# Expert layers: gathers issued ahead in GpSimd's program, value tables off VectorE

**Trace summary.** How to read it: one execution, slowest core, us unless ns; L and a number is a source line. 1 busy time by engine, 2 the same in 40 slices (tenths; PEclk the granted TensorE clock), 3 DMA queues, 4 the chain that set the end, 5 groups by cost and what they waited for, 6 DMA issues and landing times.

```text
span 1837.9 us, 27818 instructions
## 1 busy us (share of the span) xinstructions
PE 1569.6 (85%) x9882; PEld 1188.7 (65%) x9890; DVE 1058.8 (58%) x2954; ACT 905.9 (49%) x2034; POOL 390.2 (21%) x488
## 2 busy tenths in 40 slices
PE   7999957999499999999677799999998787885566
PEld 5677637999366767676437576677764676774444
DVE  7767743121566666676577555555555633115887
ACT  4888822332166666666368355555553012223366
POOL 1000012222233232333320100000001024443734
PEclk9999988999699999999888899999999899997889
DMA  5000048996300000000000200000001368883001
GB/s 164 2 1 2 1 138 327 332 326 222 112 7 7 7 7 7 7 1 1 1 1 1 87 7 7 6 7 7 1 1 58 124 196 260 276 274 105 1 12 35
DMA packets 57496, 143.92 MB, mean 78 GB/s; under 512 B 8208, under 2 KB 35088, under 8 KB 51088
## 3 DMA queue, kind: packets, MB, share of 16 engines
q1 hardware_dynamic: 49296, 123.80, 19.8%
q0 software_dynamic: 5952, 16.26, 2.5%
q10 hardware_dynamic: 2112, 2.10, 0.4%
HBM read 127.72 MB, written 14.42 MB: 77 GB/s over the span
## 4 chain that ended last, share of the span: by engine, by line
PE 64%; DVE 16%; ACT 6%; DMA 5%; issue 4%; POOL 3%; POOLq 1%; SPq 0%; DVEq 0%; ACTq 0%
PE bank L1425 8%; PE bank L1479 7%; PE bank L947 6%; PE bank L1492 6%; PE bank L997 5%; PE bank L1466 5%; PE bank L1429 5%; DMA e2a<-normed_h,e2a 4%; PE bank L1409 3%; PE bank L669 3%; PE bank L1831 2%; PE bank L685 2%; PE bank L700 2%; ACT p1f L1547 1%; PE bank L2044 1%
## 5 line engine op out<-in xcount | busy, mean ns | idle before, releaser
L1676 DVE TENSOR_REDUCE small<-bank 128x1 f32<-128x512 f32 x128 | 82.5, 686 | 108.8 <-PE bank L1479 108.8
L1016 ACT ACTIVATE e2a<-bank,WB 128x128 f32<-128x128 f32 x156 | 44.5, 368 | 194.0 <-PE bank L997 144.9
L1672 DVE CUSTOM_DVE_ANT_0 p1f<-bank,p1f 128x512 f32<-128x512 f32 x128 | 83.2, 687 | 81.0 <-PE bank L1479 81.0
L1550 ACT ACTIVATE p2f<-bank,small 128x512 f32<-128x512 f32 x128 | 86.8, 682 | 86.2 <-DVE small L1676 86.2
L741 ACT ACTIVATE l<-l,small 128x256 f32<-128x256 f32 x256 | 108.9, 502 | 32.5 <-DVE small L807 32.2
L1547 ACT ACTIVATE p1f<-p1f,small 128x512 f32<-128x512 f32 x128 | 91.2, 714 | 67.5 <-DVE small L1672 67.1
L399 POOL TENSOR_SCALAR rs<-mv 128x4 f32<-128x4 f32 x16 | 3.6, 225 | 567.2 <-DVEq L229 551.6
L807 DVE CUSTOM_DVE_ANT_0 l<-bank,small 128x256 f32<-128x256 f32 x256 | 90.8, 420 | 13.4 <-PE bank L685 12.5
L1425 PE MATMUL bank<-WA,HT 128*128 128x256 f32 x384 | 93.4, 387 | 4.9 <-DVE p1f L1617 4.9
L1561 ACT ACTIVATE p2f<-bank 128x512 f32<-128x512 f32 x128 | 75.1, 598 | 40.6 <-PE bank L1466 39.1
L1016 ACT ACTIVATE e0a<-bank,WB 128x128 f32<-128x128 f32 x128 | 36.5, 368 | 96.4 <-PE bank L997 96.4
(11 more groups left out here) (414 smaller groups left out, 3817.7 us busy)
## 6 DMA issues: line engine op xcount, KB each, us to landing
WB<-in_L2pack SPq DMA_DIRECT2D x39, 514.0 KB
WB<-in_L2pack SPq DMA_DIRECT2D x39, 512.0 KB
WB<-in_L0pack SPq DMA_DIRECT2D x16, 1028.0 KB
WB<-in_L0pack SPq DMA_DIRECT2D x16, 1024.0 KB
e0a<-in_L0pack SPq DMA_DIRECT2D x7, 1028.0 KB
e0a<-in_L0pack SPq DMA_DIRECT2D x7, 1024.0 KB
e2a<-given_y SPq DMA_DIRECT2D x8, 512.0 KB, 5.6
WB<-in_ctx ACTq DMA_DIRECT2D x4, 512.0 KB
```

The source lines that it names most:

```text
L1550: ins = a.e.activation(P, k.bank(x), ACT.Exp, bias=self.mx[:, m:m + 1], accum_out=self.sm[:, m:m + 1])
```

**Old kernel.**

| | before |
|---|---|
| median of 3 executions | 1836.48 us (1834.88 to 1841.38) |
| the profiled execution: time, span | 1839.67 us, 1837.9 us |
| TensorE busy | 1569.6 us, 85% |
| VectorE busy | 1058.8 us, 58% |
| ScalarE busy | 905.9 us, 49% |
| GpSimd busy | 390.2 us, 21% |
| DMA traffic | 143.92 MB, mean 78 GB/s |

**Reference program.**

```python
# L0
router_probs = softmax(x_flat @ gate_w)
expert_idx = argmax(router_probs)
for e in range(8):
    h = gelu(x_flat @ w1[e] + b1[e], approximate=False)
    y = h @ w2[e] + b2[e]
    out = out + where(expert_idx == e, expert_w, 0.0)[:, None] * y
# L2
vals, idx = top_k(softmax((x @ Wg + bg) / 5.0), 2)
gates = mask / (sum(mask) + 1e-9)        # mask: vals at idx
y = sum over e of gates[e] * (gelu(x @ W1[e] + b1[e]) @ W2[e] + b2[e])
```

**Modification.** GpSimd's program issues five gathers ahead of its loop in place of three, and in turn i the gather of block i+5 in place of i+3, ahead of the scatter of block i. The wait on the transposes of the block that had the buffer before stands in `gather` now. The two halves of `values` are made by GpSimd (`tensor_tensor`) and ScalarE (`activation` with Copy, behind the table load for Gelu), both released by a new flag `parted`; TensorE waits for both before the list's matmuls.

```diff
--- before.py
+++ after.py
@@ -894,6 +894,7 @@
         nq = self.nq = nf // 4
         self.logits, self.counted, self.exped = f("e_logits", 1), f("e_counted", 1), f("e_exped", 1)
         self.lt, self.ltc = f("turned", 4), f("pt", 4)
+        self.parted, self.valued, self.laned = f("e_parted", 1), f("e_valued", 1), f("e_laned", 1)
         self.seated, self.listed, self.named = f("e_seated", n // 8), f("e_listed", 1), f("e_named", 2)
         self.routing = f("e_routing", 3)
         self.xt_t, self.xt_d = f("e_xt_t", nt), f("e_xt_d", nt)
@@ -930,6 +931,8 @@
     def slots_pe(self, t):
 
 
+        t.wait_ge(self.valued, 1)
+        t.wait_ge(self.laned, 1)
         for n in range(self.n):
             if n % 8 == 0:
                 t.wait_ge(self.seated, n // 8 + 1)
@@ -1005,6 +1008,8 @@
         a.wait_ge(self.routing, self.SHIFTED)
         a.e.activation(self.E, self.E, ACT.Exp).then_inc(self.exped.sem, 1)
         a.e.activation(self.first_gelu, k.nhalf[:, 0:1], ACT.Gelu)
+        a.wait_ge(self.parted, 1)
+        a.e.activation(self.values[:, :, 1, :], self.inblk, ACT.Copy, scale=self.pid).then_inc(self.laned.sem, 1)
         for i in range(self.nt):
             w, g = self.w[i % self.nwb], self.gb[i % 2]
             a.wait_ge(self.dn, i - 1)
@@ -1107,10 +1112,8 @@
         v.chain(e.tensor_scalar(blk, self.posf, -63.5, 1.0 / 128, ALU.add, ALU.mult))
         v.chain(e.tensor_scalar(blk, blk, MAGIC, MAGIC, ALU.add, ALU.subtract))
         e.tensor_tensor(self.inblk, blk.rearrange("p (n o) -> p n o", o=1).to_broadcast([128, n, nt]),
-                        k.iota[:, 0:nt].rearrange("p (o b) -> p o b", o=1).to_broadcast([128, n, nt]), ALU.is_equal)
+                        k.iota[:, 0:nt].rearrange("p (o b) -> p o b", o=1).to_broadcast([128, n, nt]), ALU.is_equal).then_inc(self.parted.sem, 1)
         v.chain(e.scalar_tensor_tensor(out=seat, in0=blk, scalar=-128.0, in1=self.posf, op0=ALU.mult, op1=ALU.add))
-        e.tensor_tensor(self.values[:, :, 0, :], self.inblk, k.iota[:, 1:n + 1].rearrange("p (n o) -> p n o", o=1).to_broadcast([128, n, nt]), ALU.mult)
-        e.tensor_scalar(self.values[:, :, 1, :], self.inblk, self.pid, None, ALU.mult)
         for i in range(n):
             ins = e.tensor_scalar(self.onehot[:, i, :], self.lanes, seat[:, i:i + 1], None, ALU.is_equal)
             if i % 8 == 7:
@@ -1194,20 +1197,23 @@
         k, n = self.k, self.n
         self.fence.pass_(g, "po")
         self.norm.po(g)
+        g.wait_ge(self.parted, 1)
+        g.e.tensor_tensor(self.values[:, :, 0, :], self.inblk, k.iota[:, 1:n + 1].rearrange("p (n o) -> p n o", o=1).to_broadcast([128, n, self.nt]),
+                          ALU.mult).then_inc(self.valued.sem, 1)
         g.wait_ge(self.named, 1)
         g.wait_ge(self.stored, 4)
-        for i in range(3):
+        for i in range(5):
             self.gather(g, i)
         g.wait_ge(self.named, 2)
         for i in range(self.nt):
-            if i + 3 < self.nt:
-                g.wait_ge(self.xt_t, i + 1)
-                self.gather(g, i + 3)
+            if i + 5 < self.nt:
+                self.gather(g, i + 5)
             g.wait_ge(self.yc, i + 1)
             g.e.indirect_dma_start(out=self.y, out_offset=bass.IndirectOffsetOnAxis(ap=self.place[:, i:i + 1], axis=0),
                                    in_=self.ys[i % 3], in_offset=None).then_inc(self.ay[i % 3].sem, 16)
 
     def gather(self, g, i):
+        g.wait_ge(self.xt_t, i - 2)
         g.e.indirect_dma_start(out=self.xs[i % 3], out_offset=None, in_=self.h,
                                in_offset=bass.IndirectOffsetOnAxis(ap=self.source[:, i:i + 1], axis=0)).then_inc(self.ax[i % 3].sem, 16)
 
```

**Outcome.** The kernel after takes 1805.91 us (median of 4 executions, 1802.05 to 1808.81), the kernel before beside it 1836.85 us (1834.88 to 1841.38).

What follows compares the result with a forecast made beforehand. The prediction took TensorE, waiting for gathered rows in the second expert layer, as the bound, with DMA traffic capping the gain. Loop 18 us plus slot lists 2.5 us, 20.5 us off 1836.5, gave 1816 us, range 1806 to 1828.

Steps and rivals of the forecast that it cites:

- the size of this term: Second expert layer's block loop: earlier gathers win 18 of the 25.3 us that TensorE waits on gathered rows.
- 2.5 us for the value tables: Slot lists of both expert layers: taking two tables off VectorE ahead of the one-hots saves 2.5 us.
- one period of lead was too short: Second expert layer: transposes start 5.7 us after their gather's issue, while a block takes 4.7 us.
- The forecast of about 12 us of lead: Second expert layer: gathers issued three blocks before use get about 12 us of lead against 5.7.
- 25.3 us as all that the loop could give: Second expert layer: TensorE waits 25.3 us on gathered rows, most of what it lacks.
- a DMA share of 91.5%: Second expert layer: the same bytes in 158 us raise the DMA engines' busy share from 79% to 91.5%, capping the gain.
- waits for weights: Second expert layer: with traffic so dense, some waits for weights replace gather waits, so only 18 us are won.
- 3.2 us were forecast: Slot list: GpSimd makes its table of 1,248 elements in an estimated 3.2 us, inside VectorE's 5.29 us of one-hots.
- The prediction's way to the slow side: One-hots hold GpSimd off, list matmuls come 3 us later, weight loads cancel the loop's gain: about 1840 us; slower 0.03.
- The place of the gain: Gain mostly in the second expert layer's loop, 18 us, the rest in the slot lists, 2.5 us.
- the wait that ends: Second expert layer: TensorE's waits on gathered rows, 25.3 us, of which 18 us are won.
- The sum of 20.5 us: Whole kernel: 18 us from the second expert layer's loop plus 2.5 us from the slot lists.

**Why the prediction was wrong.**

**The main cause.** The kernel became 31 us faster because the indirect gathers in the second expert layer go out early enough. With the early gathers alone the kernel took 1803.8 us against 1839.7 us before; with the moved value tables alone it took 1838.7 us. In the profiles the block loop of that layer shrank from 178.9 to 143.7 us, 35.2 us. The first expert layer, whose blocks take 7.2 us, never waited for a gather inside its loop and gained nothing. The step of the prediction that failed is the size of this term, 18 us where it was 35.2 us; a smaller one, 2.5 us for the value tables, measured nothing.

**What the loop was bound by.** The prediction said that one period of lead was too short, which holds, and took the waits named in the trace as the price. But the loop was paced by a ring. Timeline of the kernel before:

```profile
1564.18 1.89 PE L947 MATMUL bank<-WB,e2a 128*128 128x256 f32 x8
...
1566.21 0.43 DVE L1164 TENSOR_TENSOR e2a<-bank,HT 128x256 f32<-128x256 f32 x1 [1.41 <-PE bank L947]
1566.92 0.99 POOL L1207 DMA_INDIRECT given_y<-e2a  x1 [2.12 <-DVE e2a L1164]
1568.21 0.97 POOL L1211 DMA_INDIRECT e2a<-normed_h,e2a  x1 [0.30 <-issue]
...
1573.25 0.44 PE L982 MATMUL bank<-ident,e2a 128*128 128x128 f32 x2 [0.79 <-DMA e2a<-normed_h,e2a]
1573.53 1.89 PE L947 MATMUL bank<-WB,e2a 128*128 128x256 f32 x8
```

The down matmuls of block i end at 1566.07. The result is copied and scattered, and only behind this scatter does GpSimd issue the gather of block i+4, at 1568.21 (2.1 us). The gather has landed and is transposed from 1573.25 on (5.0 us), and the down matmuls of block i+2 behind it end at 1575.42 (2.2 us). Together 9.35 us for two blocks, 4.68 us each, beside the 4.71 us that the loop's length gives. At the 19 places of the loop where the transposes waited for a gather it was 3.8 to 6.1 us from its issue to them, 5.4 us in the middle, so the ring is not equally long each time. TensorE by itself needs only 3.73 us. With one gather more ahead the same ring spans three blocks, 3.1 us each, and 3.5 us each even with the slowest gather, which is under 3.73 us; so with four ahead the kernel already took 1804.2 us, and five is more than needed. Timeline of the kernel after:

```profile
1563.23 0.38 PE L985 MATMUL bank<-ident,e2a 128*128 128x128 f32 x2
...
1563.89 0.97 POOL L1217 DMA_INDIRECT e2a<-normed_h,e2a  x1 [0.44 <-issue]
...
1566.97 0.38 PE L985 MATMUL bank<-ident,e2a 128*128 128x128 f32 x2
...
1570.70 0.38 PE L985 MATMUL bank<-ident,e2a 128*128 128x128 f32 x2
...
1574.43 0.38 PE L985 MATMUL bank<-ident,e2a 128*128 128x128 f32 x2
```

A pair of transposes every 3.73 us, and the gather at 1563.89 is for the pair at 1574.43, 10.5 us ahead. The forecast of about 12 us of lead, three blocks, was right in kind and a little long: three blocks of 3.73 us are 11.2 us, and the gather goes out 0.7 us behind the start of the transposes that free its buffer.

**The size of the loop's term, too small twice.** The prediction counted 18 us for the loop, and it became 35.2 us shorter. First, and larger, it took 25.3 us as all that the loop could give, 9.9 us too little. That was the sum of TensorE's waits put down to gathers on its matmul rows, 19 of them. On the rows of its weight loads the same view of the kernel before has more:

```profile
PEld bank L982 <- DMA e2a<-normed_h,e2a: 32.2, 24, 3.1
PEld bank L997 <- issue: 3.7, 3, 2.1
```

Rows of the trace make up the rest. At the same transposes 1.6 us of waits went to ScalarE's name and 1.0 us to issue. Behind a wait TensorE has to start anew: from the start of such a pair of transposes to the next wait it worked 3.95 us (1568.51 to 1572.46, 1573.25 to 1577.20) in place of 3.73 us, which for 24 waits makes an estimated 5 us. And one wait was followed by a lower clock. Timeline and window of the kernel before:

```profile
1558.51 0.44 PE L982 MATMUL bank<-ident,e2a 128*128 128x128 f32 x2 [2.90 <-DMA e2a<-normed_h,e2a]
1558.78 2.91 PE L947 MATMUL bank<-WB,e2a 128*128 128x256 f32 x8
...
1560.00:1562.00 2.00, 2.00 (x7) 1.64 (x7) 0.17 (x1) 0.00 (x0) 0.00 (x0) 0.50 0.63 245
```

TensorE had idled 2.90 us; behind it the granted clock was 0.50, and the 8 matmuls took 2.91 us in place of 1.89, the next 16 took 2.64 in place of 1.95, 1.7 us more. Together that is 34.6 of the 35.2 us. The kernel with the tables alone moved shows the same once in this loop, behind a wait of 2.57 us; with the early gathers alone, and in the whole change, the clock stayed at 1.00 through the loop.

Second, the prediction let only 18 of the 25.3 us be won, 7.3 us less, since it worked out a DMA share of 91.5% and expected waits for weights. The share did rise, to 0.90, and the rate to 322 GB/s, but not one wait for weights appeared in that loop. The share told how busy the engines were, not that a load came late. A likely reason, which no run tests, is that weights have four buffers there, so that each load has blocks of time to land.

**The value tables, too large.** The prediction counted 2.5 us for taking two tables off VectorE ahead of the one-hots, with GpSimd's table made beside them at no cost. With the tables alone moved the time stayed where it was, ratio 0.9999 (0.998 to 1.0017). From the block table's start to the first gather it was 5.98 us before and 5.86 us after in the first expert layer, 10.98 and 11.18 us in the second. VectorE's first one-hot took 2.27 us in place of 0.25 us while GpSimd's table (2.28 us, where 3.2 us were forecast) ran, and 0.81 us in the first layer, where that table takes 0.81 us. In both layers the one-hot ended with GpSimd's table, 0.04 to 0.05 us behind it, and later than ScalarE's. So what left VectorE's program came back as a stalled instruction. With GpSimd's table alone back on VectorE every one-hot took 0.25 us, and the path in the second layer 10.53 us: ScalarE's table gave 0.45 us there, GpSimd's cost more than that. The Trainium skill, in "SBUF — State Buffer", section "SBUF: two separate sides", says that a VectorE operation in a two-port mode and a GpSimd operation share one port pair under an exclusive lock: whichever starts first holds it for its whole instruction, while the other blocks. The trace agrees with that rule, 2.27 us beside 2.28 us with GpSimd first; no row names the mode that the one-hots ran in. The prediction's way to the slow side had the victim reversed: it feared that the one-hots would hold GpSimd off, and GpSimd, which had started 0.06 us sooner (1436.06 against 1436.12), held the one-hots.

**What held.** The place of the gain and the wait that ends held, and so did that the first expert layer's loop gains nothing. With five issued ahead each gather goes out right behind the transposes that free its buffer, as forecast. The sum of 20.5 us was short because the loop's 18 us were 35 us, and the lists' 2.5 us were none; the second error hid a little of the first. The whole time lies just under the forecast range. The median ended 31 us faster rather than 35. In the profiled pair (33.6 us) 4.2 us were lost ahead of that layer, where TensorE's granted clock was 0.50 in place of 1.00 for a few microseconds, and 2.7 us were gained before that place and behind the layer. The clock's part goes with neither part of the change: with the early gathers alone the kernel lost as much there, with GpSimd's table put back and the gathers early it lost nothing, and with the tables alone moved it lost part. The loop's own length with three gathers ahead was 178.9 us in one execution and 175.5 us in another, so the loop's gain is known to some 3 us.

**What to carry to other kernels.**

Where a prefetch is issued from inside the loop that it feeds, follow the ring once around: from the event that lets it go, through its landing and use, to the same event some blocks on, and divide by the number of blocks. If that is above the engine's own time for a block (here 4.7 against 3.7 us), the difference times the number of blocks is the gain (about 1 us x 38), and the ring also says how far ahead is enough. The waits named in the trace were less than what was gained here, 25.3 or 32.2 us against 35.2: behind each wait TensorE also had to start anew, and one wait was followed by a lower clock. And an instruction moved from VectorE to GpSimd is not off VectorE's path when VectorE goes on at once with operations that stall beside it.

**What the runs showed of the hardware.**

- A single VectorE one-hot of 0.25 us (bf16, 128x128, one tensor input) was stretched to 2.27 us by one GpSimd `tensor_tensor` of 128x1248 bf16 that had started 0.06 us ahead of it; the 31 behind it, after that operation's end, ran at full speed. Beside ScalarE's table of 1.34 us a VectorE `tensor_tensor` of 128x1248 took 1.46 us, as it did without.
- GpSimd made the table of 128x1248 bf16 in 2.28 us; VectorE had needed 1.46 us.
- A gather of 128 rows of 1 KB took 3.8 to 6.1 us from issue to use where it was waited for, at 259 GB/s of other and own traffic; 0.97 us of that are GpSimd's.
- The DMA engines carried 322 GB/s over 144 us at a busy share of 0.90, with gathers, scatters and weight loads mixed, and TensorE waited for none of them.
- In the two profiled executions with three gathers ahead, TensorE's granted clock fell to 0.50 once in the loop, behind waits of 2.90 and 2.57 us; a wait of 2.76 us in the first of them was followed by none.
